# Unmasked self attention in a two-layer decoder: value products of two key tiles given back to back, four sets of probabilities in place of two

## What was changed

Where there is no mask (`causal` is false), `probs` has four sets in place of two, and the value products are given in pairs of key tiles: at key tiles 0 and 2 the eight matmuls of the two key tiles before, and none at key tiles 1 and 3. The causal self attention stays as it was.

```diff
-    PROBS = 3 if causal else 2
+    PAIRED = not causal
+    PROBS = 4 if PAIRED else 3
...
                             if n + 2 < N:
                                 max_tile(n + 2, i)
                             if h == (3 if causal and j == 0 else 1) and (n, j) != (0, 0):
-                                with_values(*((n, j - 1) if j else (n - 1, TT - 1)))
+                                if not PAIRED:
+                                    with_values(*((n, j - 1) if j else (n - 1, TT - 1)))
+                                elif j % 2 == 0:
+                                    for back in (2, 1):
+                                        with_values(*((n, j - back) if j else (n - 1, TT - back)))
                         for use in chunk(b, g, j):
                             side_work(*use)
-                with_values(N - 1, TT - 1)
+                for back in ((2, 1) if PAIRED else (1,)):
+                    with_values(N - 1, TT - back)
```

## The computation

```python
def attention(x, qkv_w, proj_w, proj_b, q_norm_w, k_norm_w):   # x: (8, 512, 256) after layer norm
    qkv = (x @ qkv_w.T).reshape(B, N, 3, H, Dh)
    q, k, v = qkv[:, :, 0], qkv[:, :, 1], qkv[:, :, 2]
    q, k = rmsnorm(q, q_norm_w) * scale, rmsnorm(k, k_norm_w)   # per head
    att = softmax(q k^T)                                        # no mask
    return (att v) @ proj_w.T + proj_b                          # added to the stream
```

## Baseline

| what | before |
|---|---|
| time, median of 3 runs | 2469.56 us |
| profiled execution | span 2460.5 us |
| TensorE matmuls busy | 2217.1 us (90%) |
| VectorE busy | 1407.9 us (57%) |
| ScalarE busy | 1184.3 us (48%) |
| mean granted TensorE clock | 0.967 |

### Its profile

How to read it: one execution, slowest core, us unless ns; L and a number is a source line. 1 busy time by engine, 2 the same in 40 slices (tenths; PEclk the granted TensorE clock), 3 DMA queues, 4 the chain that set the end, 5 groups by cost and what they waited for, 6 DMA issues and landing times. The chain is left out here.

```text
span 2460.5 us, 43406 instructions
## 1 busy us (share of the span) xinstructions
PE 2217.1 (90%) x13480; PEld 1390.6 (57%) x13481; DVE 1407.9 (57%) x3651; ACT 1184.3 (48%) x2803; POOL 823.4 (33%) x976
## 2 busy tenths in 40 slices
PE   7899998788986799899999999889985899999998
PEld 5344443354645566533333333345553799999997
DVE  4676776335864443577777777366655534343443
ACT  1666666523542563277777777523323433333332
POOL 3333333244432321333332321055431433333333
PEclk8999999899998899999999999999998999999999
DMA  6344434113220410323333333100009122222221
GB/s 163 105 134 130 137 126 129 48 48 129 90 80 34 114 42 1 97 82 99 105 104 95 104 100 100 56 10 10 9 19 381 51 34 36 34 36 34 36 34 23
DMA packets 160820, 196.94 MB, mean 80 GB/s; under 512 B 27238, under 2 KB 121104, under 8 KB 160528
## 3 DMA queue, kind: packets, MB, share of 16 engines
q1 hardware_dynamic: 145008, 175.47, 22.6%
q0 software_dynamic: 13680, 17.84, 4.4%
q10 hardware_dynamic: 1968, 1.60, 0.5%
HBM read 124.83 MB, written 70.12 MB: 79 GB/s over the span
## 5 line engine op out<-in xcount | busy, mean ns | idle before, releaser
L510 ACT ACTIVATE self_probs<-self_score_ps 128x512 f32<-128x512 f32 (+3 forms) x1024 | 472.3, 516 | 245.8 <-PE self_score_ps L878 240.9
L678 DVE TENSOR_REDUCE self_neg_max<-self_max_ps 128x1 f32<-128x512 f32 x512 | 328.2, 684 | 121.6 <-PE self_max_ps L867 117.8
L867 PE MATMUL self_max_ps<-self_k_stack,self_q_stack 96*128 96x512 bf16 (+3 forms) x1024 | 344.1, 343 | 42.1 <-DVE self_neg_max L675 30.6
L878 PE MATMUL self_score_ps<-self_q_stack,self_k_stack 99*128 99x512 bf16 (+3 forms) x1024 | 337.3, 344 | 14.6 <-ACT self_probs L510 13.3
L2784 ACT ACTIVATE x_stream<-experts_up_ps,experts_bias_now 128x128 f32<-128x128 f32 x568 | 161.9, 368 | 351.9 <-PE experts_up_ps L2996 351.9
L675 DVE CUSTOM_DVE_ANT_0 self_masked<-self_max_ps,self_later 128x256 f32<-128x256 f32 (+3 forms) x512 | 229.2, 487 | 120.8 <-PE self_max_ps L867 98.6
L2996 PEld LDWEIGHTS experts_up_ps<-experts_tileT,x_stream 128*128 128x128 f32 x2272 | 267.4, 194 | 5.2 <-issue 1.6
L2996 PE MATMUL experts_up_ps<-experts_tileT,x_stream 128*128 128x128 f32 x2272 | 267.8, 277 | 1.3 <-DVE x_stream L2906 1.3
L3006 PE MATMUL experts_down_ps<-experts_down,x_stream 128*128 x1136 | 256.8, 379 | 0.0
L893 PE MATMUL self_out_ps<-self_probs,self_values 128*32 128x512 f32 (+3 forms) x2048 | 234.3, 530 | 12.6 <-POOL self_probs L366 6.5
L878 PEld LDWEIGHTS self_score_ps<-self_q_stack,self_k_stack 99*128 99x128 bf16 x1024 | 98.2, 98 | 253.9 <-ACT self_probs L510 184.5
(11 more groups left out here) (338 smaller groups left out, 3730.4 us busy)
## 6 DMA issues: line engine op xcount, KB each, us to landing
self_parts_dram<-self_parts SPq DMA_DIRECT2D x64, 384.0 KB, 2.7
self_q_stack<-self_parts_dram SPq DMA_DIRECT2D x384, 64.0 KB, 2.3
self_k_stack<-self_parts_dram SPq DMA_DIRECT2D x360, 64.0 KB, 2.3
self_out_dram<-self_o_raw SPq DMA_DIRECT2D x60, 256.0 KB, 2.1
crossx_out_dram<-crossx_o_raw SPq DMA_DIRECT2D x16, 512.0 KB, 2.7
experts_up<-moe_up_dram SPq DMA_DIRECT2D x8, 1024.0 KB, 9.2
experts_down<-moe_down_dram SPq DMA_DIRECT2D x8, 1024.0 KB, 10.5
self_o_now<-self_out_dram SPq DMA_DIRECT2D x30, 256.0 KB
```

Source lines behind the costliest of these rows:

```text
L510: act.activation(probs[:, GH * ((4 * n + j) % PROBS) + h, 0:w], score_ps[:, (16 * n + i) % 3, 0:w], ACT.Exp).then_inc(exp_done, 1)
L678: dve.tensor_reduce(neg_max[:, n % 2, t, h:h + 1], max_ps[:, i % 2, 0:w], AX, ALU.max, negate=True).then_inc(max_read, 1)
L867: last = pe.matmul(max_ps[:, i % 2, 0:w], q_stack[0:ROWS, h, P * t:P * t + P], k_stack[0:ROWS, h, 0:w], start=True, stop=True)
L878: last = pe.matmul(score_ps[:, m % 3, 0:w], k_stack[0:KROWS, head, P * j:P * j + P], q_stack[0:KROWS, head, S - w:S], start=True, stop=True)
```

## Forecast, written ahead of the run

TensorE was taken to bound the unmasked self attention; 14.7 us saved by pairing less 6 us given back at full PSUM banks made about 8.5 us less, 2461 us, with 2448 to 2477 us in 8 cases of 10.

## Timing with the edit

The kernel needs nearly the same time, 0.31% more.

| what | before | after |
|---|---|---|
| time, median of 12 runs each | 2468.30 us (2460.13 to 2472.97) | 2474.77 us (2472.31 to 2480.18) |
| ratio to before, 95% interval | 1 | 1.0031 (1.0019 to 1.0043) |
| profiled execution: span | 2460.5 us | 2473.1 us (its own time 2474.87 us) |
| TensorE busy | 2217.1 us (90%) | 2234.2 us (90%) |
| mean granted TensorE clock | 0.967 | 0.965 |

The kernel became slower by 6.5 us in the medians, 0.3%, where about 8.5 us faster was forecast. The two profiled executions are 12.6 us apart, since the one before was a fast one: its span of 2460.5 us would go with a time of some 2462 us by the 1.8 us between time and span after the change, and the median is 2468.3 us. The time is lost in the unmasked self attention.

The account below looks back on a forecast made before the run.

Parts of the forecast that it names:

- TensorE sets the pace: Unmasked self attention: TensorE busy 97 to 98 us of each 100, VectorE and ScalarE 73 to 77, so TensorE savings shorten the time.
- The saving of a pair: Value products: each visit pays 0.23 us for switching in and out; pairing makes 64 visits of 128, 14.7 us less.
- The banks' slack of some 1.2 us hides most of it: Key tiles 1 and 3: full PSUM banks stop TensorE in two or three per sequence; remaining cost 0.8 us each sequence, 6 us.
- The rival of the prediction: Odd key tiles bound by ScalarE and VectorE: 28 us lost less 14.7, near 2483 us; slower by over 0.3% given 0.18.

## Afterwards

### Why the prediction was wrong

**The main cause.** Giving the value products of two key tiles together took away the pause in the middle of key tiles 1 and 3 (the odd ones). TensorE there sends four tiles of the maxima pass with 0.44 us from one to the next, and they share two PSUM banks, which VectorE has to free. From the start of a tile until its bank takes another one is 1.16 us, of which the reduction is 0.69, and VectorE's reductions start 0.60 us apart. So the third tile is 0.29 us late and the fourth 0.15 us, 0.44 us per odd key tile, about 26 us over the 60 of them that have a maxima pass. The trace agrees: these third and fourth tiles are late by 27.2 us in all after the change and 0.1 us before. Over all tiles of the maxima pass the spacings from a score tile to the next maxima tile exceed their minimum by 34.4 us after the change and 8.6 us before. With VectorE's reduction cut to half the columns (424 ns in place of 684) in both kernels, the paired one took 2455.5 us and the unpaired one 2466.2 us: the loss became a gain, as was forecast in kind.

**"TensorE sets the pace": right, but read too coarsely.** It is busy for 98 us of 100 before and after, while the stretch from the first score tile to the last tile of the maxima pass grew from 492.4 to 502.5 us. The Trainium skill, Trainium Kernel Development and Optimization, section Performance Expectations, calls matmul busy time a bad metric for how close a kernel is to roofline, since matmuls are pipelined. The trace agrees that it hides waits: a record of 0.38 us over a spacing of 0.22 us hides a wait of 0.15 us, and VectorE's busy time per 100 us, which fell from 73.6 to 71.6 us (1300 to 1400 us), tells more.

**The saving of a pair, 0.23 us, 14.7 us in all: right.** One visit of the value products takes 1.00 us and a pair 1.86 us, with 0.09 us on the way in for each, so a pair saves 0.23 us, 14.7 us over 64 pairs. The Trainium skill, TensorEngine Tiling (Array Packing), section Key Properties, says that changing the tiling mode drains TensorE. The trace agrees: the second tile's products, in the same mode, add 0.86 us, while the first ones cost 1.00 us and 0.09 us on the way in.

**"The banks' slack of some 1.2 us hides most of it", 0.8 us per sequence, 6 us in all: this step failed.** It compared sums: the work of VectorE and ScalarE in an odd key tile against TensorE's work there with side work included. By sums only two or three of the eight odd key tiles of a sequence looked short. But side work comes at the end of the key tile, after the four tiles, and can't help the third one; only what stands between the tiles does. The two banks' slack is used up by the first two tiles. VectorE was idle before the first, and that did not help, since it can't reduce a tile ahead of time. So nearly every odd key tile pays (59 of the 60 third tiles are late), and the maxima pass loses 25.8 us more than before, 3.2 us per sequence in place of 0.8. The step also named ScalarE beside VectorE; the waits that grew are VectorE's, and the delays from a maxima tile to the next score tile fell from 7.4 to 5.4 us. With the products of the odd key tiles only moved behind the four tiles, and nothing paired, the kernel took 2487.4 us against 2470.6, 17 us slower, which shows the lost pause by itself. Four sets without the new order changed nothing (ratio 0.9998, 0.9988 to 1.0008).

**The rival of the prediction (2483 us, two or three odd key tiles a sequence bound for 1.5 us each) had the sign and not the mechanism.** It looked at totals too. The loss is small and nearly everywhere, not large and in a few places. That the measured 2474.8 us lies inside the forecast's 2448 to 2477 us is luck as far as the mechanism goes: the loss was four times the assumed one, and the range was wide enough for both signs.

**The sum, corrected.** The profiled stretch holds 59 of the 64 pairs. There 25.8 us are lost at the maxima pass and 13.6 us saved by the pairs. The visits also lose 3.5 us less in delays ahead of them (3.8 us before, 0.3 us after), which before mostly were waits for ScalarE's copy of the result bank, and one pair at half pace (a lower clock, told below) costs 1.4 us more. That makes about 10 us slower, and the stretch grew by 10.1 us; the other spacings changed by up to 2 us either way and nearly cancel. The medians grew by only 6.5 us. The profiled execution before was some 6 us faster than its median, so single traces can't say where the difference of 3.6 us lies.

### What to carry to other kernels

Before moving a long operation of the pacing engine, ask which short-buffered consumer rests during it: a block that looks like pure cost may be the pause that keeps a two-bank queue from filling. Judge buffer slack by the order of the work inside a burst (number of tiles in a row, banks, pace of both sides, and the time from the start of a tile until its bank is free again), not by sums over a tile or a share of busy time. If a pairing saves switches but makes a longer burst, either the consumer must be faster or something else must stand in the middle of the burst.

### What the runs showed of the hardware

The granted clock can drop in a stage that is nearly always busy, and where it does differs from trace to trace. After the change TensorE waited 1.42 us for ScalarE before 1520.44 us, and from 1521.90 on its matmuls ran at about half pace, the lower of the two levels (1.2 and 2.4 GHz): tiles 0.42 us apart, and a value product pair of 3.29 us (1525.21 to 1528.50) in place of 1.86.

```profile
1520.44 0.39 PE L879 MATMUL self_score_ps<-self_q_stack,self_k_stack 99*128 99x512 bf16 x1 [1.42 <-ACT self_probs L511]
...
1523.79 0.63 PE L868 MATMUL self_max_ps<-self_k_stack,self_q_stack 96*128 96x512 bf16 x1
1524.22 0.63 PE L879 MATMUL self_score_ps<-self_q_stack,self_k_stack 99*128 99x512 bf16 x1
1524.64 0.63 PE L868 MATMUL self_max_ps<-self_k_stack,self_q_stack 96*128 96x512 bf16 x1
1525.21 3.36 PE L894 MATMUL self_out_ps<-self_probs,self_values 128*32 128x512 f32 x16
1528.50 0.39 PE L879 MATMUL self_score_ps<-self_q_stack,self_k_stack 99*128 99x512 bf16 x1
```

The windows of the same execution give the granted clock (the number before the last two):

```profile
1500.00:1520.00 20.00, 18.55 (x99) 7.04 (x90) 13.96 (x23) 11.21 (x21) 2.91 (x9) 1.00 0.41 115
1520.00:1540.00 20.00, 18.93 (x86) 4.76 (x90) 13.08 (x21) 13.75 (x27) 0.84 (x4) 0.83 0.25 78
```

Before the change TensorE waited longer at this place, 2.38 us, and its clock stayed at 1.00:

```profile
1510.73 0.39 PE L878 MATMUL self_score_ps<-self_q_stack,self_k_stack 99*128 99x512 bf16 x1 [2.38 <-ACT self_probs L510]
```

So the length of this one wait does not decide it. Before the change the first drop in this stage came after 1560 us, where TensorE had waited 4.07 us for ScalarE.

The wait itself comes from a DMA: ScalarE waits there for the softmax sums to come back from memory, 2.93 us before and 2.83 us after the change, 5.79 us in the kernel with four sets only:

```profile
1512.06 0.63 ACT L500 ACTIVATE self_sums<-self_sums 128x512 f32<-128x512 f32 x1 [5.79 <-DMA self_sums<-self_out_dram]
```

TensorE then stood still for 5.24 us and went on at the slower pace for about 9 us. The longer wait and the slower pace make up nearly all of the 7.0 us by which its profiled stretch (499.4 us) is longer than before, with the same median time. A single trace of this kernel thus carries up to some 7 us that are not the order of its work, so stretches that differ by less should not be read as an effect.
